# A two-layer vision tower on eight cores: the later weight loads wait for the first third of the embedding table

### What is the reference?

```python
h = patches(x) @ W.T + b                       # (16, 36, 768) @ (768, 256)
h = concat([cls_token, h]) + pos_embed
h = concat([cls_tok, h])                       # (16, 38, 256)
h = h + diff_attention(layernorm(h), Wq, Wk, Wv, Wo, ...)
h = h + ffn(layernorm(h), weight, disha)
h = h + causal_attention(layernorm(h), q_proj, k_proj, v_proj, o_proj)
h = h + top1_experts(layernorm(h), W_router, W1, b1, Wo, bo, gamma, beta)
```

### What does the change do?

One wait is put into SyncE's list of loads. The semaphore `d_embed[0]` reaches 16 when the first third of the table is in SBUF. The constants and every load behind them on this queue are issued after that; the three thirds are issued as before, and the small table of row embeddings is on ScalarE's queue as before.

```diff
             for i in range(TOK_LOADS):
                 c = slice(i * PC // TOK_LOADS, (i + 1) * PC // TOK_LOADS)
                 sp.dma_start(embed_sb[:, c], embed[:, c]).then_inc(d_embed[i], 16)
+            sp.wait_ge(d_embed[0], 16)
             sp.dma_start(const_sb[:], const).then_inc(d_const, 16)
             for i in range(3):
                 sp.dma_start(wqkv_sb[:, i], wqkv[:, i]).then_inc(d_qkv[i], 16)
```

### Where does the old version spend its time?

One profiled execution on the slowest core, in us unless ns is written; L12 is line 12 of the kernel. 1 busy time (PEld: TensorE's weight loads), 2 busy tenths in 40 slices (PEclk: granted clock), 3 DMA queues, 4 the chain that ended last, 5 costly groups with the idle time before them and its releaser, 6 DMA issues.

```text
span 62.4 us, 1222 instructions; the slowest of 8 cores (61.3 to 62.4 us)
## 1 busy us (share of the span) xinstructions
PE 54.6 (88%) x466; PEld 46.6 (75%) x466; DVE 27.1 (43%) x96; ACT 22.7 (36%) x64; POOL 12.7 (20%) x37
## 2 busy tenths in 40 slices
PE   4999575989999979999999999999999999999400
PEld 3766223677988757869959769999999999999300
DVE  1000000767969923327779872579710611000560
ACT  2500000055939647337847513822430110131900
POOL 6920001747903982000002200300000000000000
PEclk9999999999999999999999999999999999999995
DMA  0897999999979999999963000000000000000001
GB/s 0 194 257 129 200 272 316 329 335 315 277 248 352 299 341 373 289 352 331 320 241 118 21 0 0 0 0 0 0 10 0 0 0 0 0 0 0 0 0 53
DMA packets 2549, 9.32 MB, mean 149 GB/s; under 512 B 452, under 2 KB 880, under 8 KB 1776
## 3 DMA queue, kind: packets, MB, share of 16 engines
q1 hardware_dynamic: 2480, 9.19, 47.8%
q10 hardware_dynamic: 64, 0.06, 0.4%
HBM read 9.17 MB, written 0.08 MB: 148 GB/s over the span
## 4 chain that ended last, share of the span: by engine, by line
PE 63%; DVE 13%; DMA 13%; ACT 2%; issue 2%; SPq 1%; DVEq 0%; ACTq 0%
PE psum L608 19%; DMA embed_sb<-in_embed 13%; PE psum L308 8%; PE psum L575 5%; PE psum L299 4%; PE psum L549 3%; PE psum L462 3%; PE psum L317 2%; PE psum L404 2%; DVE prod L833 2%; DVE psum L835 2%; PE psum L324 2%; PE psum L339 2%; PE psum L359 2%; SPq L266 1%
## 5 line engine op out<-in xcount | busy, mean ns | idle before, releaser
L608 PE MATMUL psum<-wide,w_sb 128*128 128x128 f32 (+1 forms) x112 | 14.6, 270 | 0.0
L608 PEld LDWEIGHTS psum<-wide,w_sb 128*128 128x128 f32 x112 | 14.0, 192 | 0.0
L299 PE MATMUL psum<-still 128*128 128x256 bf16 x50 | 8.9, 332 | 0.9 <-POOL still L1040 0.9
L299 PEld LDWEIGHTS psum<-still 128*128 128x128 bf16 x50 | 5.8, 121 | 2.5 <-POOL still L1040 0.9
L575 PE MATMUL psum<-wo_sb,wide 128*76 128x128 f32 x32 | 5.9, 274 | 0.0
L339 PE MATMUL psum<-embed_sb 128*76 128x256 f32 x12 | 3.6, 428 | 1.8 <-DMA embed_sb<-in_embed 1.8
L800 DVE BATCH_NORM_STATS2 stats<-psum 76x6 f32<-76x256 f32 x1 | 0.4, 428 | 10.1 <-PE psum L339 10.1
L339 PEld LDWEIGHTS psum<-embed_sb 128*76 128x76 f32 x12 | 1.9, 172 | 3.4 <-DMA embed_sb<-in_embed 2.7
L665 ACT ACTIVATE hc0T<-psum 128x76 f32<-128x76 f32 x2 | 0.4, 234 | 10.2 <-PE psum L350 10.2
L754 ACT ACTIVATE wide<-up_b 128x76 f32<-128x76 f32 x6 | 1.5, 264 | 7.0 <-DVE up_b L983 7.0
L983 DVE TENSOR_TENSOR up_b<-psum,b_tok 128x76 f32<-128x76 f32 x5 | 1.2, 237 | 6.4 <-PE psum L608 6.1
(11 more groups left out here) (198 smaller groups left out, 101.3 us busy)
## 6 DMA issues: line engine op xcount, KB each, us to landing
w_sb<-in_w SPq DMA_DIRECT2D x4, 1024.0 KB, 19.6
wl_sb<-in_wl SPq DMA_DIRECT2D x1, 1024.0 KB, 11.1
wo_sb<-in_wo SPq DMA_DIRECT2D x1, 1024.0 KB, 15.5
embed_sb<-in_embed SPq DMA_DIRECT2D x3, 332.0 KB, 6.1
wqkv_sb<-in_wqkv SPq DMA_DIRECT2D x3, 256.0 KB, 9.6
w_sb<-in_w SPq DMA_DIRECT2D x1, 640.0 KB, 8.6
const_sb<-in_const SPq DMA_DIRECT2D x1, 217.5 KB, 8.6
out<-y SPq DMA_DIRECT2D x1, 80.0 KB, 1.7
```

What stands on the lines that cost most here:

```text
L299: mm(o, still[:, :].to_broadcast([P, P]), still[:, :].to_broadcast([P, WARM]), start=not started, stop=not started, skip_group_check=True)
L608: last = mm(o[:, 0:n], w1_sb[:, f, c * NX + e, :], xm[:, e, c, 0:n], start=(k == 0), stop=(k == NX * EC - 1), skip_group_check=True)
```

### What were the times without the change?

| what | value |
|---|---|
| median of 3 runs | 63.41 us (63.22 to 63.46) |
| the profiled execution | 64.23 us |
| its span on the slowest core (core 7) | 62.4 us |
| spans of the 8 cores | 61.3 to 62.4 us |
| granted TensorE clock, by core | 0.985 to 1.000 |
| TensorE matmul busy | 54.6 us, 88% of the span |
| VectorE, ScalarE, GpSimd busy | 27.1, 22.7, 12.7 us |
| bytes moved | 9.32 MB, mean 149 GB/s |

### Faster or slower?

Faster: a run takes 0.86% less time than it did.

| | kernel before | kernel after |
|---|---|---|
| median of 20 runs | 63.59 us | 63.01 us |
| ratio to before, 95% interval | | 0.9914 (0.9893 to 0.9936) |
| time of the profiled execution | 64.23 us | 62.95 us |
| its spans on the 8 cores | 61.3 to 62.4 us | 60.6 to 61.2 us |
| last third of the table first used, 8 cores, median and latest | 9.54, 10.05 us | 8.55, 8.81 us |

The kernel became faster by 0.86%, 0.55 us; the two profiled executions lie 1.28 us apart.

What follows compares the result with a forecast made beforehand. The prediction took the embedding table's arrival to bound the kernel: about 2.1 us gained at the projection, cut to 1.3 us for later weights, so 63.41 - 1.3 = 62.1 us, range 61.0 to 63.6 us.

Steps and rivals of the forecast that it cites:

- The last third of the table: Landing of the embedding table's last third, estimated at 7 to 7.8 us instead of 10.05 us.
- The wait it would end: At the projection, the last third held TensorE 1.07 us longer, until 10.05 us; ending such waits gains about 2.1 us.
- What TensorE is bound by then: Projection limited by TensorE itself, running from 5.14 us and ending at 9.0 instead of 11.1 us.
- What would be given back: If the 640 KB output and feed-forward weights still land near 15.2 us, gain falls to about 1.0 us; 1.3 us taken.
- The mechanism: Constants and attention weights, issued from 2.12 us, share DMA engines with the table; the change frees its second and third thirds.
- The way to slower: Attention weights keep 9.6 us to landing, arrive near 14 us; time about 64.3 us, chance of slower 0.15.

### Why the prediction got the direction right and missed the size

The forecast was 1.3 us faster, 62.1 us. The kernel became 0.55 us faster, 63.01 us. Eight profiles stand behind what follows: two of the kernel before, two of the kernel after, and one of each of four kernels that issue part of the held loads early. The main cause of what was measured: as long as nothing is issued behind the table until its first third has landed, the rest of the table comes in faster, 234 to 239 GB/s instead of 141 to 182 GB/s from 4.5 to 5.5 us (mean of the eight cores), and the projection of the slowest core ends earlier. All else hangs on that end: from it to the end of the span 51.2 to 51.5 us pass on 62 of the 64 cores of the eight profiles, whatever was held (52.1 and 52.5 us on the other two). One transfer issued behind the table is enough to lose this: with only the 217.5 KB of constants issued early the time was 0.999 of that before, with only the first 256 KB of attention weights 0.9996, against 0.9914 and 0.9925 with all of them held.

**The last third of the table.** The prediction estimated its landing at 7 to 7.8 us. It landed at 7.77 us in the first profile after and 8.12 us in the second (medians of the cores), and at 8.08 and 8.57 us on the slowest core of each. So the estimate held at its upper end for the middle core of one profile and was 0.3 to 0.8 us early for the rest of these. It took table and row table as 1.06 MB; in the units of the GB/s line they are 1.08 MB, which moves its lower end by 0.1 us.

**The wait it would end.** The prediction took the use of the last third at 10.05 us from the one profiled execution, and a gain of 2.1 us at the projection from that. This step failed first. That execution took 64.23 us where the median was 63.41 us, and both were known before the change ran. A second profile of the same kernel took 63.43 us, and its slowest core used the last third at 9.29 us. Of the 1.24 us between 10.05 us and the 8.81 us of the kernel after, 0.76 us belonged to that execution and 0.48 us to the change, as far as single profiles can tell: in the second profile after, the slowest core used the last third at 8.95 us, which leaves 0.34 us. The spans over the runs that the comparisons use say the same: the slowest core took 61.8 us before and 61.2 us after (medians).

**What TensorE is bound by then.** The prediction had the projection run through from 5.14 us, ending at 9.0 us. That needs the second third by about 6.6 us. It landed at 6.91 and 6.76 us in the two profiles after (medians of the cores; 7.41 and 7.08 us in the two of before), and 1.60 us pass from the start of its products to that of the last four (7.21 to 8.81 us on the slowest core of the first profile after), where the prediction had 1.39 us (1.09 + 0.3). So the last third mostly lay there unused, and the projection ended at 9.90 us on that core: 0.63 us of the miss is the wait for the second third (7.21 us, not 6.58), 0.21 us the two products with the row table that stand before the last four. The second third moved by only 0.17 to 0.65 us, and it bounds the gain. Even in the second profile of the kernel before, six of eight cores did not wait for the last third at all.

**What would be given back.** The prediction cut the gain by 0.8 us, since the 640 KB of output and feed-forward weights might not land earlier. They did, at 13.2 us on the slowest core (medians of the cores 14.0 and 14.2 us in the two profiles after, 15.0 and 14.4 us before), and ScalarE was idle for 1.63 us between that work and its next exponential. The constants and the first part of the attention weights landed at 9.0 and 10.0 us (medians, first profile after), and the slowest core used them from 11.10 and 11.78 us on. Nothing was given back: the 1.25 us between the first profiles of the two kernels is the same at the transposes and at the last operation. So the 0.8 us stood for a cost that did not come, and it was luck that it hid part of the two errors above. The prediction also took 4.00 us for the issue of the attention weights as a stall of the queue; only the core whose rows it read had it, and the other seven took 1.5 to 1.7 us.

**The mechanism.** The prediction spoke of constants and attention weights taking their share of the DMA engines. Counted by row transfers, at most 1 KB of them had moved by 5.5 us in any of these profiles (mean of the cores), and the table was already ahead by then: 791 and 784 KB against 700 to 740 KB in the six profiles with something queued early. At 7.0 us, 70 KB of constants had moved after and 67 KB in the second profile of before. The first third landed at 4.4 to 4.6 us in all eight profiles (medians of the cores), and from 5.5 to 7.0 us the table moved no faster after (117 and 120 GB/s) than in the other six (119 to 144 GB/s). So the advantage in rate arises between 4.5 and 5.5 us, and shared bytes do not explain it. What is shown is that a transfer issued right behind the table, at 2.1 us, lowers the rate of the table before its own bytes flow; splitting it into four times as many row transfers made it no worse (ratio 0.9975). How it does so was not tried. Every run changed all eight cores alike, so it is also not shown whether a core's own queue slows its table or the queues of the other cores do. The Trainium skill, in DMA: Bandwidth & Descriptors, section "Two DMAs through the same engine are not ordered", says that descriptors of one queue of one engine start in order but are pipelined, with reading and writing as separate queues. Work begun early on the later transfers would fit that, and no run here shows it.

**The way to slower.** The prediction priced attention weights that keep 9.6 us from issue to landing. Their median fell to 5.4 us, and the last part landed at 11.7 us (median of the cores, first profile after). Less of the queue stood ahead of them by then: the first row of the constants moved at 5.68 us (median of the cores) after, and at 5.88 us before (first profiles), though they were issued about 2 to 3 us later.

### What carries over to other kernels?

Before a wait of one profile is counted as gain, set that execution's own time beside the median of the runs: here it lay 0.8 us above, and most of the wait on its slowest core was that execution's. Where the first data of a kernel bounds it, it can pay to hold what is issued behind it on the queue until part of it has landed; check when the first bytes of the held transfers move: here those of the constants moved no later. When a load comes in parts, look for the part whose landing the engine's own work does not hide; here it was the second third more often than the last.

### What did the runs show of the hardware?

A landing is that of the slowest of 16 shares. The trace holds the 16 increments of the semaphore of each load; for the second third on core 2 of the kernel after they came at these times (us):

```
4.77 4.79 4.84 4.88 4.92 5.03 5.05 5.15 5.19 5.19 5.30 5.33 5.50 5.63 7.12 7.16
```

Fourteen shares were there by 5.63 us, and the last two held the next products until 7.21 us, of which TensorE was idle for 0.46 us. Over the cores the middle share of the second third came at 5.27 us and the last at 6.91 us. The Trainium skill says in DMA: Bandwidth & Descriptors, "Why a DMA increments its semaphore by 16 and not by 1", that the engines of one DMA finish independently and the semaphore counts them; this trace agrees, with 1.5 us between the fourteenth and the fifteenth.

In these profiles the queue starts its transfers in the order of issue: with the constants first, their first row moved at 5.68 us and that of the attention weights at 7.06 us (kernel after, medians of the cores); with the first attention part issued ahead of the constants, 6.64 and 5.54 us. The median row transfer of the table took 106 ns in all eight profiles; the mean of those started after 4.5 us was 157 and 160 ns with nothing queued early and 202 to 232 ns with something. A few slow transfers, not all of them, make the difference: 8 to 9% of these took over 300 ns with nothing queued early and 15 to 20% with something, and what the others add to the mean is alike in all eight profiles (94 to 103 ns).
